# Scatter stage of a graph-network kernel: one table copy per batch in place of two

**Profiler page.** The page is one execution under the profiler, slowest core; times in us unless marked ns, Lnnn a source line. Parts: engine busy times, 40 slices in busy tenths (PEclk is TensorE's granted clock), DMA queues, the critical chain, the costliest instruction groups (busy, mean ns, idle before and its releaser), DMA issues. The chain is left out here.

```text
span 1810.3 us, 63984 instructions
## 1 busy us (share of the span) xinstructions
PE 1380.6 (76%) x21084; PEld 1154.3 (64%) x21084; DVE 1498.4 (83%) x6467; ACT 1127.5 (62%) x2282; POOL 1141.6 (63%) x1191
## 2 busy tenths in 40 slices
PE   4886878788787777887887877477738888888880
PEld 4654656666566666665666666477737887887870
DVE  9787999999999999999999999321158888888895
ACT  0232888787778877777878787463006666666660
POOL 7277777777777777777777777700006666666660
PEclk9999898888989888889888888699979999999995
DMA  6598455555655555555555555894746888888851
GB/s 243 192 323 280 145 167 175 170 168 158 176 165 166 171 175 160 163 176 168 163 161 176 165 168 172 304 308 156 266 122 201 245 239 247 244 242 244 243 170 13
DMA packets 276000, 352.47 MB, mean 195 GB/s; under 512 B 46072, under 2 KB 242826, under 8 KB 275844
## 3 DMA queue, kind: packets, MB, share of 16 engines
q1 hardware_dynamic: 241524, 294.33, 53.8%
q10 hardware_dynamic: 7200, 33.95, 5.0%
q0 software_dynamic: 27120, 22.03, 4.1%
HBM read 208.79 MB, written 141.34 MB: 193 GB/s over the span
## 5 line engine op out<-in xcount | busy, mean ns | idle before, releaser
L660 POOL DMA_INDIRECT records<-rec_r,pos_r x810 | 813.2, 1004 | 289.8 <-issue 229.9
L742 ACT ACTIVATE edges_or_nodes<-banks 128x1024 fp8e4<-128x1024 bf16 x325 | 315.0, 1023 | 12.8 <-PE banks L926 12.4
L918 PE MATMUL banks<-keys_or_work 128*128 128x128 bf16 x1300 | 181.1, 297 | 185.9 <-DVE keys_or_work L1295 164.6
L1007 PE MATMUL banks<-arena 125*128 125x81 bf16 x3900 | 260.2, 200 | 76.6 <-DVE banks L1449 45.7
L918 PEld LDWEIGHTS banks<-keys_or_work 128*128 128x128 bf16 x1300 | 135.2, 120 | 283.9 <-DVE keys_or_work L1295 256.7
L1295 DVE TENSOR_TENSOR keys_or_work<-iota_g,kcur 128x1024 bf16<-128x1024 bf16 x325 | 213.2, 697 | 79.5 <-ACT edges_or_nodes L734 28.2
L1217 DVE SCALAR_TENSOR_TENSOR same<-brow_r,room_r,earlier 128x128 bf16<-128x128 f16 x810 | 275.0, 339 | 0.0
L1007 PEld LDWEIGHTS banks<-arena 125*128 125x128 fp8e4 x3900 | 203.9, 96 | 105.8 <-DVE banks L1449 74.7
L675 POOL TENSOR_TENSOR room_or_got<-room_or_got 128x256 f32<-128x256 f32 (+1 forms) x163 | 118.5, 727 | 240.4 <-ACT room_or_got L793 240.4
L1010 PE MATMUL banks<-arena 125*128 125x32 bf16 x3900 | 251.1, 178 | 0.0
L766 ACT ACTIVATE rec_r<-banks,rec_r 128x48 f32<-128x48 f32 x810 | 172.5, 305 | 120.6 <-PE banks L899 120.0
(11 more groups left out here) (202 smaller groups left out, 2742.3 us busy)
## 6 DMA issues: line engine op xcount, KB each, us to landing
arena<-ones_dram SPq DMA_DIRECT2D x325, 192.0 KB, 2.9
ones_dram<-edges_or_nodes SPq DMA_DIRECT2D x162, 384.0 KB
records<-blank ACTq DMA_DIRECT2D x50, 663.0 KB, 7.3
arena<-records SPq DMA_DIRECT2D x325, 102.0 KB, 3.1
arena<-adj_dram SPq DMA_DIRECT2D x39, 832.0 KB, 7.2
brow_r<-bucket_dram SPq DMA_DIRECT2D x162, 160.0 KB
edges_or_nodes<-records SPq DMA_DIRECT2D x54, 465.0 KB
adj_dram<-keys_or_work SPq DMA_DIRECT2D x162, 128.0 KB
```

What stands on the lines that cost most here:

```text
L660: pool.indirect_dma_start(reach, bass.IndirectOffsetOnAxis(ap=pos_r[:, r, c:c + 1], axis=0), rec_r[:, r, c, :], None).then_inc(stored[r], 16)
L742: nc.scalar.activation(wide_s[:, k, p, GROUP * LANES:], turned_ps(p), ACT.Copy, saturate=False).then_inc(S["turn_copied"], 1)
L918: last = nc.tensor.matmul(counts_ps[:, PAIR_G * p + t // 2, :], hot[:, 2 * k + p, 1, :, t // 2 + t % 2 * 2], hot[:, 2 * k + p, 0, :, t // ...
L1007: nc.tensor.matmul(got_ps(m)[:, i, t, 0:TW], hot_t[0:L, u, 1, t, :], t3[:, p, j * TW:(j + 1) * TW], start=(p == 0), stop=(p == 2), skip_gr ...
```

**Starting point.**

| | before |
|---|---|
| device time, median of 3 runs | 1814.83 us (1812.93 to 1816.22) |
| profiled execution, its own time | 1812.0 us |
| span of the profiled execution | 1810.3 us |
| VectorE busy over the span | 1498.4 us (83%) |
| GpSimd busy over the span | 1141.6 us (63%) |
| TensorE matmul busy over the span | 1380.6 us (76%) |
| ScalarE busy over the span | 1127.5 us (62%) |
| VectorE busy from 500 to 800 us | 281.27 of 300 us |
| GpSimd busy from 500 to 800 us | 230.14 of 300 us |
| record stores (GpSimd, line 660) | first starts at 77.2 us, last at 1139.5 us |

**Task.**

```python
x = layernorm(x + gcn(src, dst, x))                    # w = dinv[src] * dinv[dst], two rounds of segment sums
gate = silu(edge_attr @ W1.T + b1) @ W2.T + b2         # one row of 48 for each edge
gate = gate + sum(emb[z[src]] * (emb[z[dst]] @ adaptW.T), -1)
cw = where(d < 6, 0.5 * (cos(pi * d / 6) + 1), 0)
msg = gate * h[dst] * (cw * mult[dst])[:, None]
agg = segment_sum(msg, src) / clip(segment_sum(mult[dst], src), 1e-8)
x = layernorm(x + layernorm(h + agg) * gamma + beta)
```

**Modification.** Four values per edge move into `meta` in place of three: the pair number joins it. The `room` table keeps three values (first place, step, limit). Per batch one copy of 4 values per edge goes from `meta` into the record tile, whose records get one more word that isn't stored; the copy of `room` into a ring of its own goes away, with its semaphore. The ranking takes the pair number from the record tile. The position chain reads first place, step and limit straight from the `room` table, at an offset that depends on the loop counter. Two later tiles move to where there is room.

```diff
-        meta_or_parts = sb("meta_or_parts", [128, CHUNKS * 3])
-        meta = meta_or_parts[:, :].rearrange("p (t i) -> p t i", i=3)
+        meta_or_parts = sb("meta_or_parts", [128, CHUNKS * 4])
+        meta = meta_or_parts[:, :].rearrange("p (t i) -> p t i", i=4)
...
-        room_or_got = sb("room_or_got", [128, CHUNKS * 4])
-        room = room_or_got[:, :].rearrange("p (t i) -> p t i", i=4)
+        room_or_got = sb("room_or_got", [128, CHUNKS * 3])
+        room = room_or_got[:, :].rearrange("p (t i) -> p t i", i=3)
...
-        y_low = room_or_got[0:L, NB * FEAT * 3 // 2:NB * FEAT * 5 // 2].rearrange("p (b f) -> p b f", f=FEAT)
+        y_low = meta_or_parts[0:L, 0:NB * FEAT].rearrange("p (b f) -> p b f", f=FEAT)
...
-        gated_r = got_room(2 * 2 * GROUP * AW).rearrange("p (u s f) -> p u s f", u=2, s=2 * GROUP)
+        gated_r = meta_or_parts[:, 3 * 2 * GROUP * AW:5 * 2 * GROUP * AW].rearrange("p (u s f) -> p u s f", u=2, s=2 * GROUP)
...
-        rec_r = sb("rec_r", [LANES, 2 * RING, BATCH, REC])
-        room_r = sb("room_r", [LANES, RING, BATCH, 4])
+        rec_r = sb("rec_r", [LANES, 2 * RING, BATCH, REC + 1])
...
-                                            rec_r[:, r, c, :], None).then_inc(stored[r], 16)
+                                            rec_r[:, r, c, 0:REC], None).then_inc(stored[r], 16)
...
+                mine = room[:, bass.ds(chunk - BATCH, BATCH), :] if back else None
...
-                        V.scalar_tensor_tensor(same[:, c, :], brow_r[:, k, c * LANES:(c + 1) * LANES], room_r[:, k, c, 0:1], earlier[:, :],
+                        V.scalar_tensor_tensor(same[:, c, :], brow_r[:, k, c * LANES:(c + 1) * LANES], rec_r[:, r, c, REC:REC + 1], earlier[:, :],
...
-                    V.tensor_copy(rec_r[:, r, :, FEAT:REC], meta[:, bass.ds(chunk, BATCH), :]).then_inc(S["meta_put"], 1)
-                    V.tensor_copy(room_r[:, k, :, :], room[:, bass.ds(chunk, BATCH), :]).then_inc(S["room_put"], 1)
+                    V.tensor_copy(rec_r[:, r, :, FEAT:REC + 1], meta[:, bass.ds(chunk, BATCH), :]).then_inc(S["meta_put"], 1)
...
-                    dve.wait_ge(S["room_put"], m + 1)
...
-                    second(V.scalar_tensor_tensor(extra, rank, float(CAP), room_r[:, b, :, 2], ALU.is_ge, ALU.mult))
-                    second(V.tensor_tensor(beyond, rank, room_r[:, b, :, 3], ALU.is_ge))
+                    second(V.scalar_tensor_tensor(extra, rank, float(CAP), mine[:, :, 1], ALU.is_ge, ALU.mult))
+                    second(V.tensor_tensor(beyond, rank, mine[:, :, 2], ALU.is_ge))
                     after(3)
-                    second(V.tensor_tensor(first, extra, room_r[:, b, :, 1], ALU.add))
+                    second(V.tensor_tensor(first, extra, mine[:, :, 0], ALU.add))
```

More of the change, by code:

```diff
@@ L200, in got_room @@
             got_at[0] += words
-            assert got_at[0] <= CHUNKS * 4
+            assert got_at[0] <= CHUNKS * 3
             return room_or_got[:, at:at + words]
@@ L321, in build @@
         names = """keys_in rows_in weight_in small_in gemb_in nodes_in const_made blank_made pads_made
-            rows_made row_step rows_stored pairs_done folded_made ranked room_put seen_low over_halved embw_done
+            rows_made row_step rows_stored pairs_done folded_made ranked seen_low over_halved embw_done
             embtab_made embtab_stored emb_gathered blocks_made blocks_put total_done rowtot_made rowpre_done over_made
@@ L1124, in _ @@
             link(V.tensor_scalar(f[1], f[3], float(CAP), float(CAP), ALU.mult, ALU.add))
-            link(V.tensor_tensor(room[:, :, 3], f[1], f[0], ALU.mult))
-            link(V.scalar_tensor_tensor(room[:, :, 0], sblk, float(NB), dblk, ALU.mult, ALU.add))
+            link(V.tensor_tensor(room[:, :, 2], f[1], f[0], ALU.mult))
+            link(V.scalar_tensor_tensor(meta[:, :, 3], sblk, float(NB), dblk, ALU.mult, ALU.add))
             link(V.tensor_scalar(f[1], sblk, float(GROUPS), float(1 - GROUPS * GROUP * LANES), ALU.is_ge, ALU.mult))
@@ L1129, in _ @@
             link(V.tensor_scalar(f[2], f[1], float(OVER * LANES), None, ALU.add))
-            link(V.scalar_tensor_tensor(room[:, :, 1], dblk, float(BLOCK * LANES), f[2], ALU.mult, ALU.add))
+            link(V.scalar_tensor_tensor(room[:, :, 0], dblk, float(BLOCK * LANES), f[2], ALU.mult, ALU.add))
             link(V.tensor_scalar(f[2], f[2], -1.0, float(OVER * LANES + (GROUPS - 1) * GROUP * LANES + 1 - 2 * CAP), ALU.mult, ALU.add))
-            link(V.tensor_tensor(room[:, :, 2], f[2], f[3], ALU.mult))
+            link(V.tensor_tensor(room[:, :, 1], f[2], f[3], ALU.mult))
             dve.wait_ge(S["embw_done"], 1)
```

**After the run.** Run time went up by 1.3%.

The changed kernel took 1837.42 us (median, 1834.92 to 1842.15) against 1813.95 us before, a ratio of 1.0131, 95% interval 1.0108 to 1.0154. The span of the profiled execution is 1833.2 us against 1810.3 us.

What follows compares the result with a forecast made beforehand. VectorE and GpSimd were taken as both nearly full in the scatter loop. VectorE saves 13 us and loses 4 to 7, gaining some 6 to 10; about 6 us was expected at the end, giving 1809 us (1799 to 1820).

Steps and rivals of the forecast that it cites:

- both engines are nearly full: Scatter loop: VectorE runs without a gap over most of a batch; GpSimd's stores, 726.6 + 223.7 us, fill 950 us.
- GpSimd carries a backlog: Scatter loop: GpSimd started 724 record stores, 144.8 batches, while VectorE read the found counts of 143; a small backlog.
- GpSimd's sum per batch: Scatter loop: five stores with gaps, 5 x 1.31 = 6.55 us, hardly change, so GpSimd has little room to follow VectorE.
- a larger backlog costs something only behind the loop: Behind the loop: adjacency loads hang on VectorE, last records on GpSimd with more backlog; about 6 us expected at the end.
- The saved copy: Scatter loop, VectorE: one copy fewer, 0.08 us from start to start, 13 us over 162 batches.
- The exposed address: Position chain, VectorE: the third operation's register work is exposed behind its wait, 0.03 to 0.05 us, 4 to 7 us overall.
- the net gain of VectorE: Scatter loop: one copy, one wait and its register value fewer, against the exposed register work; some 6 to 10 us gained.
- The forecast slower case: Position chain: all three computed addresses exposed, 0.15 against 0.08 us saved, 10 us more, 1825 us; chance of slower 0.24.
- the change would cost nothing by its layout: Scatter loop: copying 20 elements for 15 costs almost nothing; the other moved tiles cost the same where they are now.

**Why the prediction was wrong.**

Forecast were 1809 us (1799 to 1820), as a saving on VectorE; 1837.42 us came, 23 us more than before. The main cause: with the copy gone, the record stores of GpSimd set the pace of the scatter loop, at a position against VectorE's instructions in which a store takes 1.043 us on average in place of 1.004. The 810 stores follow each other with a gap of 0.30 us in both kernels, so their 31.6 us more (844.8 against 813.2 us) move the end of the last one from 1140.7 to 1170.0 us, 29 us, of which 23 us reach the end. With two steps of VectorE's batch exchanged (both build one-hot matrices, and those of a later batch's blocks are made ahead of those of the keys in place of after them) and all else as in the change, the stores took 795.2 us and the kernel 1801.28 us in place of 1837.42. With one store of five left out it took 1796.53 us, and with a second copy put back into the changed kernel 1827.29 us, 10 us less than without it, at 1.011 us per store.

- That both engines are nearly full, and that GpSimd carries a backlog, was read rightly. In the kernel before the lag of a batch's first store behind its places falls from 12.2 us at batch 12 to about 1 us from batch 108 on; in the kernel after it is 16.7 us at batch 24 and then stays between 16.7 and 22.1 us.
- The step that failed: that GpSimd's sum per batch, five stores of 1.004 us with their gaps, 5 x 1.31 = 6.55 us, "hardly changes". It was treated as a constant of the engine. It is 5 x (1.043 + 0.30) = 6.7 us after and 5 x (0.982 + 0.30) = 6.4 us with the two steps exchanged, because a store at certain positions against VectorE's instructions takes 1.15 to 1.44 us instead of 0.95. From 150 to 1100 us 203 stores took 1.1 us or more in the kernel after, 61 in the kernel before. The trace of before already held stores of 0.95 and of 1.48 us; the mean of 1.004 hid that.
- The second step that failed: that a larger backlog costs something only behind the loop, where the last records are read. Within the loop each turn (three batches) begins with a read of sorted records that waits for the stores of an earlier turn, in the one queue of the sync engine that also feeds the loop. That queue waited 233.7 us for stores in 600 us, where only waits for VectorE, 228.2 us, are listed before. So the other engines are held to the pace of the stores, which take almost the same 15 durations turn after turn.
- The saved copy: 0.08 us per batch was foreseen; 0.068 us came. The mean distance from the compare behind it to the next instruction fell by 0.064 us more, which was not foreseen: the compare took about 0.55 us in place of 0.37 in 48 of 142 batches before, in 2 of 142 after. Why is open.
- The exposed address, the register work of the third of three chain operations that read at an offset from the loop counter: 0.03 to 0.05 us was estimated, without a row that gave its size, and only for the operation that directly follows its wait. The place was right and the size was off: 0.107 us in distance of starts. By these three places the net gain of VectorE is 0.025 us per batch, 4 us in all, where 6 to 10 us were forecast. The forecast slower case, all three addresses exposed, did not happen: the first two are as close to each other as before (0.07 to 0.08 us). Its 1825 us lay nearer to the measured time, but by another cause.
- That the change would cost nothing by its layout was right: with the longer rows alone the kernel took 1815.41 us against 1814.47, and with the whole layout of the change and the two steps exchanged it was faster than before.

What the SBUF page of the Trainium skill ("SBUF — State Buffer", section "SBUF: two separate sides") says bears on this: GpSimd writes the descriptors of its DMAs through a port pair that it shares with VectorE, and is locked out while VectorE runs an operation in a mode that uses both ports, such as an fp32 copy. The trace agrees in that stores stretch from 0.95 to 1.44 us beside the key one-hots and that a changed order of VectorE's instructions changes their mean from 1.043 to 0.982 us. It doesn't show that rule itself: the key one-hots are a TENSOR_TENSOR and no copy, and with one fp32 copy per batch less the stores became longer. Which instruction holds what was not measured here.

TensorE's mean granted clock is lower after (0.77 against 0.86 of full speed from 500 to 800 us, a mix of its levels 2.4 and 1.2 GHz). It is not the cause: with the two steps exchanged it was 0.81 there and 0.76 from 800 to 1130 us, where the kernel before had 0.85, and the exchanged kernel was faster than the one before.

Open: why the stores settle in just this position, and whether the position would hold for another amount of work on VectorE.

**What to carry to other kernels.**

Where two engines are both near full, ask which one takes the pace when the other gets faster, and follow its results to every queue that waits for them: a queue that issues in order and holds for a store passes that store's delay on to all that stands behind it. A duration of an engine that runs beside another need not be a constant; look at the spread of single instructions, not only at the mean, and find what runs at the same time. When a saving makes the kernel slower, exchange two independent steps before giving the saving up: here that turned 1837 into 1801 us.

**What the runs showed of the hardware that was not expected.**

- An indirect store of 128 records took 0.95 us undisturbed and up to 1.80 us in the kernel after (0.954 at least, 1.797 at most). At least 0.30 us lay before each, in all kernels. GpSimd's work was the same in the changed kernel and in the one with two VectorE steps exchanged, and the mean store was 1.043 and 0.982 us.
- A shift of less than 0.1 us decides: in the kernel after stores that start 0.05 to 0.15 us behind the first key one-hot of a batch took 1.42 to 1.45 us (all 46), and those from 0.1 us ahead of it to 0.05 us behind it 0.95 or 0.96 us (all 64).
- Of three VectorE operations that read at an address computed from the loop counter after the change, the first two stand as close to each other as before (0.08 us), and the third, which follows a wait for a result that is just ready, came about 0.107 us later. No run has the address without the other table that it reads, so that the address is the cause is argued.
- VectorE's compare of 25x640 values took about 0.37 us or about 0.55 us. From 150 to 1100 us the longer one stands in 48 of 142 batches before the change, in 2 of 142 after it, and in 42 of 141 with a second copy put back; with the longer record rows alone, and so with both copies, in 58 of 143. What decides was not measured.
